# Two convolution layers with group norm: one matmul for group mean and variance, a reordered last convolution step, and first loads in another order

## The edit

Each partition's mean and variance, with a 1 before them, are spread to four columns of three, one per member of the group; one matmul gives every partition the triples of its group, and an aggregation on VectorE makes the group's mean and variance of them. The Newton step of the reciprocal root is written anew. In the last convolution step the even bank is finished before the odd one's own taps, and its statistics are taken on their own. The next image's row transforms come one step earlier, three of its sixteen column transforms stand ahead of the mean and thirteen behind it, each but the last three on 128 columns rather than 32. Three filler matmuls go for all images but the last, which has more. GpSimd's last row band becomes two, with new waits on the gathers. For the first image the last four channel loads are issued after four chunks of row pairs, the boxes have an order of their own, and the convolution waits for the boxes it needs. One row addition reads PSUM in place of SBUF.

```diff
+FIRST_ORDER = [0] + [c for n in range(1, GCHUNKS // 2) for c in (n, n + GCHUNKS // 2 - 1)] + [GCHUNKS - 2, GCHUNKS - 1]
...
-    out["gmean"] = (grp[:, None] == grp[None, :]).astype(f32) / (2 * C // GROUPS)
+    members = 2 * C // GROUPS
+    member = np.arange(P) // C * (C // GROUPS) + np.arange(P) % (C // GROUPS)
+    out["gmean"] = np.concatenate([(grp[:, None] == grp[None, :]) / members,
+                                   members * (member[:, None] == np.arange(members)[None, :])], axis=1).astype(f32)
...
+        triple = [sb(f"triple{n}", [P, 3]) for n in range(2)]
+        apiece = [sb(f"apiece{n}", [P, MEMBERS, 3]) for n in range(2)]
+        eps = sb("eps", [P, 1])
...
-        BANDS = [M_TILE + 1, 3 * M_TILE + 1, 5 * M_TILE + 1, HALF]
+        BANDS = [M_TILE + 1, 3 * M_TILE + 1, 5 * M_TILE + 1, 7 * M_TILE - 3, HALF]
+        BAND_AFTER = {1: 2, 3: 4, 4: 5}
...
+        BUSY, BEFORE_MEAN = 6, 3
...
+        def box_order(it, u):
+            return BOX_ORDER if it or u else FIRST_ORDER
...
             halves(0, 0)
             rows_of_channels(0, 0, range(0, XH_BUFS))
-            row_pairs(0, 0, True)
+            row_pairs(0, 0, True, range(4))
             rows_of_channels(0, 0, range(XH_BUFS, XH_CHUNKS))
+            row_pairs(0, 0, True, range(4, GCHUNKS))
             sp.dma_start(wf[:, :, :], p_w).then_inc(weight_in, 16)
             sp.dma_start(q_in, q_w).then_inc(weight_in, 16)
...
-                pool.wait_ge(tb_ready, upto(it, u, TB_ALL, 2))
                 for b in range(1, len(BANDS)):
                     top, end = BANDS[b - 1], BANDS[b]
+                    if b in BAND_AFTER:
+                        pool.wait_ge(tb_ready, upto(it, u, TB_ALL, BAND_AFTER[b]))
...
                 link(last)
                 apart(dve)
-                dve.bn_aggr(sm[n][:, 0:2], st[:, :, :]).then_inc(stat_ready, 1)
+                link(dve.bn_aggr(triple[n][:, 1:3], st[:, :, :]))
+                dve.tensor_tensor(apiece[n][:, :, :], gmean[:, P:P + MEMBERS].unsqueeze(2).to_broadcast([P, MEMBERS, 3]),
+                                  triple[n][:, :].unsqueeze(1).to_broadcast([P, MEMBERS, 3]), ALU.mult).then_inc(stat_ready, 1)
             def spread(it, u, n):
                 m = sm[n]
-                dve.wait_ge(stat_mean, upto(it, u, 4, 2 * n + 1))
-                dve.tensor_copy(m[:, 9:10], ps[1][:, 0:1])
-                link(dve.tensor_tensor(m[:, 2:3], m[:, 0:1], ps[1][:, 0:1], ALU.subtract))
-                dve.scalar_tensor_tensor(m[:, 3:4], m[:, 2:3], m[:, 2:3], m[:, 1:2],
-                                         ALU.mult, ALU.add).then_inc(stat_ready, 1)
-            def variance(it, u, n):
-                dve.wait_ge(stat_mean, upto(it, u, 4, 2 * n + 2))
-                dve.tensor_scalar(sm[n][:, 4:5], ps[0][:, 0:1], EPS, None, ALU.add).then_inc(v_ready, 1)
+                dve.wait_ge(stat_mean, upto(it, u, 2, n + 1))
+                dve.bn_aggr(m[:, 9:11], ps[1][:, 0:3 * MEMBERS]).then_inc(v_ready, 1)
+                dve.wait_ge(v_ready, upto(it, u, 2, n + 1))
+                link(dve.tensor_scalar(m[:, 4:5], m[:, 10:11], EPS, None, ALU.add))
             def scale(it, u, n):
                 m = sm[n]
                 dve.wait_ge(sd_ready, upto(it, u, 2, n + 1))
-                link(dve.reciprocal(m[:, 6:7], m[:, 5:6]))
-                link(dve.tensor_scalar(m[:, 7:8], m[:, 6:7], m[:, 6:7], m[:, 4:5], ALU.mult, ALU.mult))
-                link(dve.tensor_scalar(m[:, 7:8], m[:, 7:8], -0.5, 1.5, ALU.mult, ALU.add))
-                link(dve.tensor_scalar(m[:, 6:7], m[:, 6:7], m[:, 7:8], None, ALU.mult))
+                link(dve.tensor_scalar(m[:, 7:8], m[:, 5:6], m[:, 5:6], m[:, 4:5], ALU.mult, ALU.add))
+                link(dve.reciprocal(m[:, 7:8], m[:, 7:8]))
+                link(dve.tensor_scalar(m[:, 6:7], m[:, 7:8], m[:, 5:6], 2.0, ALU.mult, ALU.mult))
                 return dve.tensor_scalar(m[:, 8:9], m[:, 9:10], m[:, 6:7], -1.0, ALU.mult, ALU.mult)
...
                 link(dve.tensor_copy(z_t, wide[3][:, 0:4 * C]))
-                dve.tensor_tensor(z_t[0:1, 0:C], z_t[0:1, 0:C], brow[:, :], ALU.add).then_inc(z_done, 1)
+                dve.tensor_tensor(z_t[0:1, 0:C], wide[3][0:1, 0:C], brow[:, :], ALU.add).then_inc(z_done, 1)
...
-                    dst = xr[u][:, 8 * j + par:8 * j + 8:2, :]
-                    dve.tensor_tensor(dst, ps[2 * (j % 2) + par][:, :].rearrange("p (r w) -> p r w", w=W), dst,
+                    rows_at = [xr[u][:, 8 * j + odd:8 * j + 8:2, :] for odd in range(2)]
+                    dve.tensor_tensor(rows_at[par], ps[2 * (j % 2) + par][:, :].rearrange("p (r w) -> p r w", w=W), rows_at[par],
                                       ALU.add).then_inc(conv_done, 1)
-                    if par:
+                    for odd in ((par,) if j == CONV_STEPS - 1 else (0, 1) if par else ()):
                         dve.wait_ge(conv_done, upto(it, u, CONV_FILLS, n + 1))
-                        rowstats(xr[u], 2 * j)
-                        last = rowstats(xr[u], 2 * j + 1)
+                        last = dve.bn_stats(st[:, 2 * j + odd, :], rows_at[odd])
                 average(1, last)
                 spread(it, u, 1)
-                variance(it, u, 1)
...
-                        variance(it, u + 1, 0)
+                        spread(it, u + 1, 0)
...
-                act.activation(sm[n][:, 5:6], sm[n][:, 4:5], ACT.Sqrt).then_inc(sd_ready, 1)
+                act.activation(sm[n][:, 5:6], sm[n][:, 10:11], ACT.Sqrt, bias=eps[:, :]).then_inc(sd_ready, 1)
...
-            def mean(it, u, n, j):
-                pe.wait_ge(stat_ready, upto(it, u, 4, 2 * n + j + 1))
-                pe.matmul(ps[1 - j][:, 0:1], gmean[:, :], sm[n][:, 0:1] if j == 0 else sm[n][:, 3:4],
+            def mean(it, u, n):
+                pe.wait_ge(stat_ready, upto(it, u, 2, n + 1))
+                pe.matmul(ps[1][:, 0:3 * MEMBERS], gmean[:, 0:P], apiece[n][:, :, :].rearrange("p m s -> p (m s)"),
                           start=True, stop=True).then_inc(stat_mean, 1)
...
                 for kx in part:
-                    ins = pe.matmul(wide[0][:, 32 * kx:32 * kx + 32], b_t[:, 2 * kx:2 * kx + 2, :].rearrange("p k c -> p (k c)"),
-                                    dft[:, :], start=True, stop=True)
+                    times = min(4, TRUNC - kx)
+                    ins = pe.matmul(wide[0][:, 32 * kx:32 * kx + 32 * times].rearrange("p (t n) -> p t n", n=2 * TRUNC),
+                                    b_t[:, 2 * kx:2 * kx + 2, :].rearrange("p k c -> p (k c)"),
+                                    dft[:, :].unsqueeze(1).to_broadcast([P, times, 2 * TRUNC]), start=True, stop=True)
                 if part[-1] == TRUNC - 1:
...
+                def boxes_for(j):
+                    needed = max(box_order(it, u).index(r // GCHUNK + more) for r in starts(j) for more in range(2))
+                    pe.wait_ge(box_dve, upto(it, u, DVE_BOXES, min(needed + 1, DVE_BOXES)))
+                    pe.wait_ge(pool_step, upto(it, u, POOL, steps_to(it, u, needed)))
+                def taps_own(j, par, first):
+                    for h in range(2):
+                        r = starts(j)[h] + par
+                        pe.matmul(banks(j)[par][C * h:C * h + C, :], ws[:, C * par:C * par + C],
+                                  s[:, r:r + 4, :].rearrange("p r w -> p (r w)"), start=first, stop=False)
+                def taps_other(j, first):
                     for par in range(2):
                         lo = C * par
                         for h in range(2):
-                            r = starts[h] + 1 - par
-                            pe.matmul(banks[par][C * h:C * h + C, :], ws[lo:lo + C, 2 * C:3 * C],
-                                      s[lo:lo + C, r:r + 4, :].rearrange("p r w -> p (r w)"), start=False, stop=False)
-                def waves_of(j):
-                    banks = [ps[2 * (j % 2) + par] for par in range(2)]
-                    starts = [HALF // 2 * h + 4 * j for h in range(2)]
+                            r = starts(j)[h] + 1 - par
+                            pe.matmul(banks(j)[par][C * h:C * h + C, :], ws[lo:lo + C, 2 * C:3 * C],
+                                      s[lo:lo + C, r:r + 4, :].rearrange("p r w -> p (r w)"), start=par in first, stop=False)
+                def waves_of(j, par):
+                    for i in range(4):
+                        for h in range(2):
+                            ins = pe.matmul(banks(j)[par][C * h:C * h + C, W * i:W * i + W],
+                                            ft[:, 2 * (starts(j)[h] + i) + par, :], cols[:, :],
+                                            start=False, stop=(i == 3))
+                    ins.then_inc(conv_full, 1)
+                def taps_of(j):
+                    boxes_for(j)
                     for par in range(2):
-                        for i in range(4):
-                            for h in range(2):
```

(109 more changed lines are left out.)

## What the kernel has to compute

```python
def _gn(v, G=32, eps=1e-5):
    g = v.reshape(B_, G, C_ // G, H_, W_)
    m = jnp.mean(g, axis=(2, 3, 4), keepdims=True)
    s = jnp.var(g, axis=(2, 3, 4), keepdims=True)
    return ((g - m) / jnp.sqrt(s + eps)).reshape(v.shape)
...
# layer 0: 3x3 convolution plus the inverse transform of the lowest 16x16 spectrum
x_fft = jnp.fft.fftn(x, axes=(2, 3))[..., :TRUNC, :TRUNC]
out_fft = jnp.einsum('bcxy,kcxy->bkxy', x_fft, k_fft)
out = jnp.fft.ifftn(out_fft, s=(H, W), axes=(2, 3)).real
return out + conv_out + bias
...
# layer 1: 10x10 tiles at a step of 8: transform, product with the weights, inverse
Xre, Xim = _t2d(tiles, None, FWD_MATS, 1.0)
Yre = jnp.einsum('blixy,oixy->bloxy', Xre, weight_re) - jnp.einsum('blixy,oixy->bloxy', Xim, weight_im)
Yim = jnp.einsum('blixy,oixy->bloxy', Xre, weight_im) + jnp.einsum('blixy,oixy->bloxy', Xim, weight_re)
ore, _ = _t2d(Yre, Yim, INV_MATS, 1.0 / N)
...
x = x + _L0_conv_ref(_gn(x), L0_conv_conv_w, L0_conv_conv_b, L0_conv_bias)
x = x + _L1_conv_ref(_gn(x), L1_conv_weight_re, L1_conv_weight_im)
```

## Baseline

| what | value |
|---|---|
| time, median of three runs (range) | 2529.73 us (2526.83 to 2538.34) |
| profiled execution, and its span | 2539.78 us, 2537.9 us |
| TensorE matmul busy (PE) | 2391.3 us, 94% |
| VectorE (DVE) / ScalarE (ACT) / GpSimd (POOL) busy | 71% / 50% / 28% |
| shares of the chain that ended last: PE, DVE | 76%, 16% |
| DMA, mean over the span | 111 GB/s |
| granted TensorE clock, 0 to 55 us / 55 to 99.9 us / 99.9 to 251.1 us | 0.88 / 0.58 / 0.99 |
| granted TensorE clock, 2409 to 2425 us | 0.75 |

### One profiled run, no edit

The page is one execution under the profiler, slowest core; times in us unless marked ns, Lnnn a source line. Parts: engine busy times, 40 slices in busy tenths (PEclk is TensorE's granted clock), DMA queues, the critical chain, the costliest instruction groups (busy, mean ns, idle before and its releaser), DMA issues.

```text
span 2537.9 us, 65670 instructions
## 1 busy us (share of the span) xinstructions
PE 2391.3 (94%) x27748; PEld 1939.8 (76%) x27748; DVE 1808.9 (71%) x3219; ACT 1261.7 (50%) x2194; POOL 718.3 (28%) x984
## 2 busy tenths in 40 slices
PE   1799999999999999999999999999999999999987
PEld 1488695977869698695977869688695977869686
DVE  3377686877768678686877768677686777768755
ACT  1246354554636446364554636456354554636444
POOL 3615123151320415123151330415113151330410
PEclk8799999999999999999999999999999999999989
DMA  9514518054360724518054270624518054360402
GB/s 259 179 24 125 143 46 221 11 162 97 89 179 14 211 44 120 148 46 220 15 162 95 86 182 14 197 58 118 150 44 215 14 163 101 88 180 14 121 1 68
DMA packets 237063, 280.80 MB, mean 111 GB/s; under 512 B 18660, under 2 KB 215780, under 8 KB 232420
## 3 DMA queue, kind: packets, MB, share of 16 engines
q1 hardware_dynamic: 235040, 275.06, 40.2%
q10 hardware_dynamic: 1732, 1.54, 0.2%
HBM read 209.42 MB, written 67.11 MB: 109 GB/s over the span
## 4 chain that ended last, share of the span: by engine, by line
PE 76%; DVE 16%; issue 3%; ACT 2%; SPq 2%; POOL 0%; DVEq 0%; DMA 0%; POOLq 0%; ACTq 0%
PE pw L1083 15%; PE pw L1062 13%; PE ps L985 9%; PE ps L1135 7%; DVE u L650 7%; PE ps L1041 6%; DVE s_x L636 6%; PE ps L991 5%; PE ps L1108 4%; PE ps L1001 3%; PE pw L904 3%; PE pw L969 2%; PE pw L925 2%; PE pw L941 2%; PE pw L935 1%
## 5 line engine op out<-in xcount | busy, mean ns | idle before, releaser
L435 POOL TENSOR_TENSOR pairs<-s_x 128x504 f32<-128x504 f32 (+1 forms) x272 | 278.2, 1023 | 1026.7 <-DMA s_x<-in_x_dram 814.3
L1062 PE MATMUL pw<-fwd,xp 100*128 100x100 f32 x4096 | 547.4, 279 | 12.9 <-issue 7.0
L636 DVE COPY s_x<-pw 64x400 f32<-64x400 f32 x768 | 440.0, 573 | 132.2 <-PE pw L1062 122.8
L1062 PEld LDWEIGHTS pw<-fwd,xp 100*128 100x128 f32 x4096 | 513.1, 197 | 21.9 <-DVE s_x L636 9.5
L785 ACT COPY xp<-ps 100x512 f32<-100x512 f32 x512 | 297.6, 585 | 291.9 <-PE ps L1041 290.5
L1083 PE MATMUL pw<-wf,s_x 128*128 128x128 f32 x3200 | 394.9, 279 | 1.6
L1083 PEld LDWEIGHTS pw<-wf,s_x 128*128 128x128 f32 x3200 | 371.1, 192 | 4.9 <-issue 4.1
L820 ACT COPY u<-pw 128x512 f32<-128x512 f32 (+1 forms) x416 | 235.2, 569 | 256.0 <-PE pw L1083 256.0
L650 DVE TENSOR_TENSOR u<-ps,u 100x512 f16<-100x512 f32 x512 | 313.3, 683 | 47.3 <-ACT u L831 44.5
L1041 PE MATMUL ps<-ident,s_x 128*100 128x128 f32 x2048 | 322.2, 285 | 15.3 <-DVE s_x L617 15.1
L516 DVE BATCH_NORM_STATS2 st<-xr 128x6 f32<-128x512 f32 x512 | 318.2, 682 | 22.2 <-DMA xr<-in_x_dram 17.8
(11 more groups left out here) (83 smaller groups left out, 2342.9 us busy)
## 6 DMA issues: line engine op xcount, KB each, us to landing
xr<-in_x_dram SPq DMA_DIRECT2D x64, 1024.0 KB, 15.7
out_dram<-xr SPq DMA_DIRECT2D x256, 256.0 KB, 3.4
s_x<-in_x_dram SPq DMA_DIRECT2D x496, 128.0 KB, 3.0
xp<-in_x_dram SPq DMA_DIRECT2D x128, 256.0 KB, 3.7
u<-in_x_dram SPq DMA_DIRECT2D x128, 256.0 KB, 3.5
wf<-in_p_w_dram SPq DMA_DIRECT2D x1, 3200.0 KB, 12.6
xr<-in_q_w_dram SPq DMA_DIRECT2D x1, 3200.0 KB, 19.7
s_x<-in_x_dram SPq DMA_DIRECT2D x16, 96.0 KB, 2.4
```

The costliest lines, as they stand in the source:

```text
L435: pool.tensor_tensor(two[:, :, 1:W - 1], dst[:, :, 0:W - 2], dst[:, :, 2:W], ALU.add).then_inc(pool_step, 1)
L636: ins = dve.tensor_copy(dst, src[:, v])
L1062: ins = pe.matmul(pw[(m // 2) % 2][:, m % 2, PX * j:PX * j + PX], px[m % 2][0:PX, P * j:P * j + P], fwd[0:PX, :], start=True, stop=True)
```

## On the chip

The kernel now needs 3.0% less time.

The changed kernel takes 2456.18 us (median of four runs, 2454.92 to 2457.26) against 2533.11 us of the kernel before beside it: a ratio of 0.9697, with a 95% interval of 0.9671 to 0.9723, or some 77 us less. The forecast was 2469 us, within 2452 to 2487.

A forecast was written before the change was run, and what follows sets the result against it. TensorE, busy 94% of the span, sets the pace; only its waits and useless work can be won. Start 22, images 33 and last image 5 us sum to 60 us, from 2529.7 to 2469 us, range 2452 to 2487.

The forecast's parts named there:

- the named terms: In 15 images: 1.0 us from group mean to tiles, 0.9 us gather wait, 0.3 us dropped mean matmul; 33 us together.
- The column matmuls: Wider column matmuls are bounded by their weight loads and should cost little; no gain was given for them.
- The clock as a danger: Three fewer fillers drop the clock in every image: 75 us, giving 2544 us; chance of any slower result 0.03.
- The chain from the mean to the tiles: Group mean to first tile transposes, every image: one mean-and-variance matmul and separate last-bank statistics cut 4.87 to some 3.8 us.
- The two shorter bands: GpSimd's last row band, every image: two shorter bands win most of TensorE's 1.19 us gather wait, 0.9 us.
- The mean of the other normalisation: Every image: dropping one mean matmul of the other normalisation saves 0.3 us.
- The start: First image: loads some 17 us sooner, row addition some 6 us shorter, convolution starting on five of seventeen chunks; 22 us taken.
- The last image: After the mean, where eight spectrum matmuls take 1.87 us: more filler and a shorter chain save some 5 us.

## Review

### Why the prediction was right, and where it was wrong

The time of 2456.18 us lies in the forecast range of 2452 to 2487 us, near its lower end: the forecast took 60 us off, the chip 77 us. The largest single part of the gain is a term that the forecast did not have: the column transforms' matmuls on 128 columns instead of 32 keep TensorE's granted clock at 1.00, its upper level of 2.4 GHz, while the next tiles begin. Alone they brought the kernel before from 2535.37 to 2502.90 us. Inside the images the named terms brought 21.8 us of the 33 us forecast, and the clock 28.1 us. That the time lies in the range is in part luck: with the column matmuls on 32 columns, which the forecast valued much the same, the changed kernel takes 2506.29 us, outside it.

**The column matmuls, the step that failed.** The forecast said that the wider matmuls are bounded by their weight loads and cost little. That is true: 26 of their records take 3.07 us at 32 and at 128 columns alike. But it gave them no gain, and it began from the premise that only TensorE's waits and its work without use can be won. With the width alone added to the kernel before, the time fell from 2535.37 to 2502.90 us, and with the width alone taken from the changed kernel it rose from 2456.18 to 2506.29 us. In the second image of the kernel before, the granted clock was 1.00 while the narrow matmuls ran and 0.53 in the 3.4 us behind them; with the wide ones it is 1.00 in both. In the fifteen images with a successor the width alone brought 28.1 us, by the stages from the convolution to the first products.

**The clock as a danger.** The forecast's strongest way to a slower time was that three filler matmuls fewer would let the clock fall in every image, for 75 us in all. The clock had been falling all along. Eight spectrum matmuls took 2.03 us in the second image of the kernel before, and eight of the same form took 1.03 us less than four microseconds later; the forecast saw such a difference in the last image alone. And the danger was real: with narrow matmuls the changed kernel took 48.4 us more from the tiles to the products (395.0 against 346.6 us), the kernel before 24.5 us more (383.4 against 358.9 us). Whether the three fillers are the reason was not run apart. It was the matmuls said to cost little that kept the danger away.

The Trainium skill, page "TensorE: Matmul & The Clock Gate", section "What's actually happening", says that the array runs throttled by default and that its activity releases it, and gives two levels, 1.2 and 2.4 GHz; the trace agrees on the levels, with a granted clock of 0.50 from 294.1 to 297.3 us in the second image of the kernel before and 1.00 ahead of that. The same page of the Trainium skill, in its section "HAM oscillation — how this bites in real kernels", tells of a clock that falls because TensorE waits for a DMA. Here no such wait stood ahead of the fall: the engine was busy 4.92 of the 5.30 us before the tiles, and the one wait among them, for VectorE's gather, was 0.39 us.

**The chain from the mean to the tiles.** Forecast 1.0 us an image. From the group mean to the first tile transposes of the second image it came so, 3.82 us rather than 4.87 us, but the stage as a whole gave 0.85 us: at full clock the time from the convolution to the tiles takes 41.96 us in the kernel before with wide columns, and 41.11 us in the changed one. One matmul for mean and variance, the last bank's statistics alone, three fillers fewer and the row transforms a step earlier make this up together; their shares were not run apart.

**The two shorter bands.** GpSimd's last row band in two pieces was to win most of a wait of TensorE for a gather: forecast 0.9 us an image, measured 0.82 us. With the band in one piece again the stage from the tiles to the products took 23.93 us, not 23.11 us, and the kernel 2470.34 us.

**The mean of the other normalisation.** This step failed too, at a small price. The next image's first norm has its mean in the stage from the weight products to the next convolution. Forecast was 0.3 us an image less for one matmul dropped there; the stage got 0.2 us longer (84.44 to 84.64 us in most images). The timeline of the kernel before, second image, shows why there was nothing to win:

```profile
331.47 1.11 PE L1062 MATMUL pw<-fwd,xp 100*128 100x100 f32 x8 [0.43 <-issue]
332.42 0.30 PE L885 MATMUL ps<-sm,gmean 128*128 128x1 f32 x2
332.58 0.62 PE L1041 MATMUL ps<-ident,s_x 128*100 128x128 f32 x4
```

and that of the changed kernel:

```profile
297.28 1.11 PE L1095 MATMUL pw<-fwd,xp 100*128 100x100 f32 x8 [0.55 <-issue]
298.23 0.31 PE L899 MATMUL ps<-apiece,gmean 128*128 128x12 f32 x2
298.39 0.62 PE L1074 MATMUL ps<-ident,s_x 128*100 128x128 f32 x4
```

The matmul that is left stands in this place in both, and from the spectrum matmuls to the transposes pass 1.11 us in both. The one dropped had run earlier (330.76 us), in a stretch where TensorE waited before the spectrum matmuls in any case (0.43 us before, 0.55 us after). What makes the stage 0.2 us longer was not isolated.

**The start.** Forecast 22 us, measured 27.7 us. The loads were forecast some 17 us sooner; TensorE's first matmul on the last of them came 15.1 us sooner, at 44.27 us. With the old order of the loads and of the boxes put back together the convolution started 17.9 us later, and the kernel took 2473.18 us; the two orders were not run apart. The addition of one row was forecast 6 us shorter, and took 0.21 us, not 6.53 us: with its operand in SBUF it took 5.80 us in another run beside GpSimd's work on the weights, with the operand in PSUM 0.21 us beside the same work. The Trainium skill, page "SBUF — State Buffer", section "Who interferes with whom", says that a VectorE instruction with two inputs in SBUF contends with a GpSimd instruction that reads SBUF; this trace agrees. In the changed kernel the addition runs at 62.2 us and GpSimd reaches the weights at 75.45 us, so the earlier loads alone might have spared it that wait; this was not run.

Not in the forecast was the clock of the start: its column matmuls took 3.76 us at 1.00, not 7.04 us at 0.50. How much of that is the width's was not shown. With the width alone they took 3.76 us too, but there the clock was at 1.00 before the first of them, where the kernel before stood at 0.50. With narrow ones in the changed kernel they took 5.26 us, and the convolution started 2.5 us later. The parts overlap and do not add up to 27.7 us.

**The last image.** Forecast 5 us, measured 5.8 us between the two profiled executions; its spectrum matmuls take 1.03 us for eight, not 1.87 us. Part of that may be a difference between executions: with the width alone, which leaves the last image's code as it was, it took 149.6 us and not 153.3 us, and that is 2.1 us above the 147.5 us after.

So in the fifteen images 28.1 us (clock) + 12.4 us (bands) + 12.9 us (chain) - 3.5 us (the other mean's stage) make the 49.9 us where 33 us were forecast; with the start's 27.7 us and the last image's 5.8 us that is the 83.5 us between the two profiled executions, of which that of the kernel before lay 6.7 us above its median.

### What to carry to other kernels

When the same instruction takes nearly twice as long in one place as in another of the same kernel, look at the granted clock there before the time is put down to a wait or a chain. A matmul that is bounded by its weight load can be given more columns for nothing (here 3.07 us for 26 records, at 32 and at 128 columns), and such columns are a filler that costs no instruction; inside an image they were worth more (28.1 us) than any of the reordering (12.9 and 12.4 us). And two repairs of one wait, as the earlier loads and the operand in PSUM, are not to be added up unless each was run alone.

### What was not expected of the hardware

In the second image of the kernel before, the clock fell behind a stretch in which TensorE was busy 4.92 of 5.30 us, most of it with matmuls of 32 columns. With these on 128 columns and nothing else changed it held behind a stretch in which TensorE was busy just as long, 4.92 of 5.30 us. The busy time does not tell the two apart; the granted clock behind them does (0.53 and 1.00 over 3.40 us).

In the changed kernel VectorE waits for a load of constants before its first statistics, and they begin at 23.93 us, not at 13.76 us as before:

```profile
23.93 9.60 DVE L535 BATCH_NORM_STATS2 st<-xr 128x6 f32<-128x512 f32 x16 [22.95 <-DMA ident<-in_c_ident_dram]
...
34.56 0.57 PE L899 MATMUL ps<-apiece,gmean 128*128 128x12 f32 x2 [34.56 <-DVE apiece L542]
```

The first group mean comes at 34.56 us, 5.4 us later than before (29.17 us). What the start lost by it was not measured.
